# Gate logits between two transposes, a split ranking, and expert joins one chunk earlier

**Trace summary.** How to read it: one execution, slowest core, us unless ns; L and a number is a source line. 1 busy time by engine, 2 the same in 40 slices (tenths; PEclk the granted TensorE clock), 3 DMA queues, 4 the chain that set the end, 5 groups by cost and what they waited for, 6 DMA issues and landing times.

```text
span 119.3 us, 2689 instructions; the slowest of 8 cores (118.7 to 119.3 us)
## 1 busy us (share of the span) xinstructions
PE 107.9 (90%) x1080; PEld 84.3 (71%) x1080; DVE 71.4 (60%) x195; ACT 50.3 (42%) x128; POOL 29.4 (25%) x53
## 2 busy tenths in 40 slices
PE   5889789999999999898999997989888899999990
PEld 2456567777767875586897797778357678789880
DVE  0444883646471827899998179350066396697851
ACT  4045379788886024111100543129720247754300
POOL 6219994000000000795790401200003000000000
PEclk9999999999999999999999999999999999999997
DMA  3357988990000000000000000000000000000001
GB/s 55 74 104 213 298 286 296 296 333 24 8 0 0 5 5 0 0 0 5 0 3 0 0 0 0 5 0 0 0 0 0 5 3 0 0 0 0 0 0 44
DMA packets 1486, 6.16 MB, mean 52 GB/s; under 512 B 185, under 2 KB 962, under 8 KB 1346
## 3 DMA queue, kind: packets, MB, share of 16 engines
q1 hardware_dynamic: 1250, 5.80, 16.2%
q10 hardware_dynamic: 224, 0.19, 0.5%
HBM read 5.86 MB, written 0.13 MB: 50 GB/s over the span
## 4 chain that ended last, share of the span: by engine, by line
PE 67%; DVE 13%; ACT 9%; issue 5%; DMA 2%; POOL 1%; DVEq 0%; ACTq 0%; POOLq 0%
PE bank L1405 12%; PE spread L1156 5%; PE bank L1135 5%; PE spread L1175 4%; PE bank L1245 3%; PE bank L1380 3%; DMA xin<-x_in_dram 2%; PE bank L1382 2%; PE bank L1355 2%; ACT sq L527 2%; ACT prod L527 2%; PE bank L1356 2%; PE spread L1201 2%; ACT pm L481 2%; DVE nmx L750 2%
## 5 line engine op out<-in xcount | busy, mean ns | idle before, releaser
L1405 PE MATMUL bank<-idle 128*128 128x256 f32 (+3 forms) x82 | 21.1, 390 | 2.9 <-POOL idle L561 1.3
L1405 PEld LDWEIGHTS bank<-idle 128*128 128x128 f32 x82 | 14.0, 201 | 9.8 <-issue 1.9
L750 DVE TENSOR_REDUCE nmx<-bank 128x2 f32<-128x512 f32 x16 | 10.3, 686 | 7.9 <-PE bank L1143 7.9
L481 ACT ACTIVATE pm<-bank,nmx 128x256 f32<-128x256 f32 x32 | 12.6, 487 | 3.2 <-DVE nmx L750 3.2
L1156 PE MATMUL spread<-w,pm 128*128 128x128 f32 x64 | 9.1, 280 | 1.5 <-ACT pm L481 1.4
L487 ACT ACTIVATE pT<-spread 128x512 f32<-128x512 f32 x16 | 8.9, 595 | 3.3 <-PE spread L1156 3.0
L1135 PE MATMUL bank<-kT,qbd 64*64 64x256 f32 x128 | 9.6, 388 | 0.0
L1156 PEld LDWEIGHTS spread<-w,pm 128*128 128x128 f32 x64 | 6.9, 140 | 2.6 <-ACT pm L481 2.2
L604 POOL TENSOR_TENSOR rs_b<-ve_b,expo 128x1 f32<-128x1 f32 x2 | 1.1, 558 | 28.8 <-DVE ve_b L796 28.3
L1143 PEld LDWEIGHTS bank<-tkw,qr 64*64 64x64 f32 x128 | 5.0, 133 | 1.9
L1175 PE MATMUL spread<-pT,tv 128*64 128x128 f32 x64 | 5.9, 286 | 0.0
(11 more groups left out here) (288 smaller groups left out, 236.7 us busy)
## 6 DMA issues: line engine op xcount, KB each, us to landing
w<-wpack_dram SPq DMA_DIRECT2D x1, 3944.0 KB, 16.0
tv<-rel_v_rows_dram SPq DMA_DIRECT2D x1, 736.0 KB, 7.0
r<-rpack_dram SPq DMA_DIRECT2D x1, 264.0 KB, 7.4
w<-wpack_dram SPq DMA_DIRECT2D x1, 263.0 KB, 4.0
r<-rpack_dram SPq DMA_DIRECT2D x1, 136.0 KB, 5.2
out_dram<-xo SPq DMA_DIRECT2D x2, 64.0 KB, 1.6
w<-wpack_dram SPq DMA_DIRECT2D x1, 125.0 KB, 3.7
w<-wpack_dram ACTq DMA_DIRECT2D x1, 125.0 KB, 4.3
```

Source lines behind the costliest of these rows:

```text
L481: a = act.activation(pm[:, s % 2, c, j], score_banks[s % 2][c][:, j * S:(j + 1) * S], exp, bias=nmx[:, i:i + 1])
L750: v.tensor_reduce(nmx[:, i:i + 2], score_banks[n % 2][c][:].rearrange("p (j k) -> p j k", j=2), AX_X, ALU.max, negate=True).then_inc(max_r ...
L1405: mm(bank_[:, 0:cols], idle[:, 0:P], idle[:, 0:cols], start=True, stop=True)
```

**Timings so far.**

| what | before |
|---|---|
| time, median of 3 runs | 123.68 us (123.37 to 123.86) |
| the profiled execution's own time | 121.14 us |
| its span, slowest core | 119.3 us (118.7 to 119.3 over the cores) |
| TensorE busy | 107.9 us, 90% |
| VectorE busy | 71.4 us, 60% |
| ScalarE busy | 50.3 us, 42% |
| chain that ended last | PE 67%, VectorE 13%, ScalarE 9%, issue 5% |

**Task.**

```python
def _L1_ffn_ref(x, gate_w, gate_b, w1, b1, w3, b3, w2, b2, sw1, sb1, sw3, sb3, sw2, sb2):
    D, H, E, K = 128, 176, 8, 2
    xf = x.reshape(-1, D)
    scores = jax.nn.softmax(xf @ gate_w.T, axis=-1)
    biased = scores + gate_b
    _, idx = lax.top_k(biased, K)
    w = jnp.take_along_axis(scores, idx, axis=-1)
    rw = jnp.zeros((T, E)).at[jnp.arange(T)[:, None], idx].add(w)
    h = silu((einsum('td,edh->teh', xf, w1) + b1) * (einsum('td,edh->teh', xf, w3) + b3))
    y = einsum('te,ted->td', rw, einsum('teh,ehd->ted', h, w2) + b2)
    return y + _expert(xf, sw1, sb1, sw3, sb3, sw2, sb2)
...
x = x + _L1_ffn_ref(_layernorm(x), ...)
```

**Patch.** Three parts. The gate logits of each half are taken right after that half's transpose has been copied out (`picks4`), and two idle products around the transposes go. The ranking is cut in two after the biased scores: the product of chunk 0 stands ahead of the first three steps, that of chunk 1 ahead of the last three. The transpose of the weights and every join of two experts stand one chunk earlier in the list; since the list is that of all engines, the sums on VectorE and the copy on ScalarE move with them.

```diff
 SECOND = ...
-             ("norm4", FIRST), ("out3", LAST), ("norm4", LAST), ("scale4", 0), ("turn4", FIRST), ("turn4", LAST)])
-LATE = once("route", "rank") + [("chunk", n) for n in range(6)] + once("turn_rw")
+             ("norm4", FIRST), ("out3", LAST), ("norm4", LAST), ("scale4", 0), ("turn4", FIRST), ("picks4", FIRST), ("turn4", LAST), ("picks4", LAST)])
+LATE = (once("route", "rank") + [("chunk", 0), ("order", FIRST), ("chunk", 1), ("order", LAST)]
+        + [("chunk", n) for n in range(2, 5)] + once("turn_rw"))
 for _p in range(NP):
-    LATE += [("chunk", n) for n in range(6 + 3 * _p, min(9 + 3 * _p, NCH + 2))] + [("join", _p)]
+    LATE += [("chunk", n) for n in range(5 + 3 * _p, min(8 + 3 * _p, NCH + 2))] + [("join", _p)]
 LATE += [("join", NP)]
 # VectorE
                 elif name == "route":
-                    dve.wait_ge(r_ps, 1)
+                    dve.wait_ge(r_ps, C)
...
                     v.tensor_tensor(bi[:], sc[:], rbc("gate_b", C), ALU.add).then_inc(sc_steps, 1)
+                elif name == "order":
                     dve.wait_ge(sc_steps, 4)
...
-                    v.tensor_tensor(above[:], others, mine, ALU.is_gt)
-                    v.tensor_tensor(tied[:], others, mine, ALU.is_equal).then_inc(sc_steps, 1)
-                    dve.wait_ge(sc_steps, 5)
-                    v.tensor_tensor(tied[:], tied[:], view(w, W_AT["earlier"][0], [[0, C], [NE, NE], [1, NE]]), ALU.mult).then_inc(sc_steps, 1)
+                    if n == FIRST:
+                        v.tensor_tensor(above[:], others, mine, ALU.is_gt)
+                        v.tensor_tensor(tied[:], others, mine, ALU.is_equal).then_inc(sc_steps, 1)
+                        dve.wait_ge(sc_steps, 5)
+                        v.tensor_tensor(tied[:], tied[:], view(w, W_AT["earlier"][0], [[0, C], [NE, NE], [1, NE]]), ALU.mult).then_inc(sc_steps, 1)
+                        return
 # TensorE
                 elif name == "turn4":
                     if n == FIRST:
-                        stay_warm(bank[1], 256, (x3_ready, 1), (ln_d, 3), (x3_ready, 2), (ln_d, 5))
-                        stay_warm(bank[1], 128, (ln_d, 6))
-                    else:
-                        stay_warm(bank[1], 128, (xfT_ps, 1))
+                        stay_warm(bank[1], 256, (x3_ready, 1), (ln_d, 3), (x3_ready, 2))
+                        stay_warm(bank[1], 128, (ln_d, 5))
...
-                elif name == "route":
-                    pe.wait_ge(xfT_ready, 2)
-                    for c in range(C):
-                        a = mm(late_bank("route", 0)[:, c * NE:(c + 1) * NE], chunk(xfT, c), wc("gateT"), start=True, stop=True)
-                    a.then_inc(r_ps, 1)
+                elif name == "picks4":
+                    pe.wait_ge(xfT_ready, nth(n))
+                    mm(late_bank("route", 0)[:, n * NE:(n + 1) * NE], chunk(xfT, n), wc("gateT"), start=True, stop=True).then_inc(r_ps, 1)
```

**Estimate beforehand.** TensorE, almost gapless in the late stage, waits in its joins for closings of the ScalarE-VectorE loop; a 0.5 us earlier front and the split are given back by earlier joins, about +0.2 us: 123.9 us, 8 in 10 between 123.2 and 124.5.

**Effect.** New time over old: 1.0226, so slower.

The changed kernel takes 124.83 us (median of 6 runs, 124.5 to 126.41) against 123.53 us for the kernel before (6 runs, 121.28 to 125.26). It is slower by 2.3%: ratio 1.0226, 95% interval 1.0153 to 1.0299. One remark is needed to read that number: the comparison sets runs aside when one die runs at a lower clock than the other, and in the changed kernel all eight cores ran at a lower clock alike, so that its runs counted and the clock is part of the 2.3%.

The account below looks back on a forecast made before the run.

Parts of the forecast that it names:

- the sum: Late stage: gains of front and split against what the earlier joins give back, about +0.2 us, no change.
- a way to slower: Late stage: clock 0.84 in the new gap, joins 2 and 3 half as long again, 125.6 us; slower by over 0.5%: 0.23.
- the new gap: TensorE ahead of join 2: done with chunk 12 at 109.6, it idles 0.9 us until chunk 11's closing.
- The front: Around the last transposes: fewer idle products and logits by half start ranking and chunk 0 0.5 us earlier.
- The split: Ranking on VectorE: chunk 0's product at 95.45 instead of 97.59, no bank waits, first closing 98.55 instead of 99.95.
- The early joins: Late TensorE: join 0 starts 1.2 us earlier, chunks 8 and 11 stand behind joins, join 3 at 112.3 against 112.02.

Follow-up runs that it names:

- the run on zeros: The changed kernel in its whole order, with zeros as moving operand of every late W1, W3 and W2 product: 123.32 us, ratio 1.0043.

**Why the prediction was wrong.**

The prediction was 123.9 us, 123.2 to 124.5, no change most likely; measured were 124.83 us and 2.3% slower. Two of its steps failed: it held TensorE's full clock through the last stage, and it put the cost of the earlier joins too low.

In what follows a chunk is 128 hidden units of the experts, a closing is VectorE's last step on two chunks, and a join is the W2 products of two experts, which wait for closings.

*Main cause.* The measured loss is for the larger part a lower granted clock of TensorE; that the change brought this clock about is not shown. In the first comparison all eight cores of the changed kernel had a mean clock of 0.961 to 0.967 in each of six runs, at a median of 122.6 us a core; in the profiled one they were granted 0.81 from 99.5 to 100.5 us on. The same program in a later set of runs kept the full clock on 72 of 80 cores and took 120.0 us there, and 122.7 us on the 8 that fell: 2.7 us for the clock, within one kernel. The rest is the new order: 120.0 against 119.2 us for the kernel before at full clock on the same chip, 0.8 us. That later set gave a ratio of 1.0052 (1.0011 to 1.0092) and a median of 123.64 us. The latter lies in the range forecast, but not because the sum was right: it had +0.2 us for what was +0.8.

*Where the prediction failed: the clock.* It held the full clock for the whole late stage, and named a lower clock only as a way to slower that would begin in the new gap ahead of a join and cost 1.7 us. The clock fell in another place and for longer: in the middle of gapless chunk products, ahead of the first new wait, and to the end of the products. The 0.84 that the prediction gave for the tail of before was a mean over 115.0 to 119.3 us, in part at full clock: the windows there have 1.00 up to 117 us, 0.98 up to 118 and 0.50 up to 119, after TensorE's last product at 116.6. The 0.81 of the changed kernel is another level and came without idleness. A fall for idleness was also what I first took it for, since the change drops two idle products and moves a third. With these put back, half the cores of the changed kernel still fell (28 of 56).

*What makes the clock fall* is not settled. It falls in the kernel before as well (8 of 56 cores on one chip, 4 of 144 on the other), in every variant that ran on real data, for two neighbouring cores together, and where the traces show it at 98.5 to 100.5 us, whatever the front, the split or the joins. On the first of those chips each variant had it on a larger share of cores than before (18 of 48 at the least), on the second the changed kernel on 8 of 80. This may mean that something in the change raises the odds. A denser order of the products alone does not account for that: the kernel before with only its idle products taken off, whose late products stand in the old order, had it on 18 of 48 too. The counts are few, cores fall by pairs, and the chip of the first comparison is not known. With zeros as data no core of 80 fell. The Trainium skill, page "TensorE: Matmul & The Clock Gate", section "Part 1: The HAM clock gate", tells of a peak-current limiter that takes a die to 13/16 of the clock when several of its cores run dense products, and that zeros do not trip. The level (0.81 against 13/16 = 0.8125) agrees, and the run on zeros does not speak against it. That the whole die falls does not hold here: with the split and the early joins alone, one pair of cores of a die had a mean clock of 0.96 and the other of 1.00. Nor do real products on all eight cores always bring it: the repeat of the change kept the full clock on 72 of 80.

*The front: right in kind, too large.* The step was that logits taken by half and fewer idle products let the ranking start earlier. I took 0.5 us; the ranking started 0.28 us earlier (94.22 against 94.50), and the front alone on the kernel before gave 0.3 us. The first transpose moved by 0.38 us as forecast, but the second could move only from 93.22 to 93.12: it stands behind the first half's logits, which start at 92.88, and its source is ready at 92.92.

*The split: right.* With the ranking cut in two, VectorE's product of chunk 0 need not wait for all of it. That product went from 97.59 to 95.69, no chunk waited for a bank, and the first closing came 1.2 us earlier (1.4 forecast; the missing 0.2 is the front's). The split alone was not run: at full clock front and split together gave 0.8 us and the front alone 0.3, which leaves about 0.5 for the split.

*The early joins: right in kind, mis-sized.* The step was that joins one chunk earlier make TensorE wait for closings and start later chunks too late. The sum had waits of 0.6 us ahead of join 0 and 0.9 ahead of join 2, and chunks 8 and 11 starved behind joins. At full clock the waits are 0.55 and 0.91 us, and the loop between ScalarE and VectorE (tanh, copy, product, closing) stretches from 2.2 to 3.25 and 3.46 us a pair. Join 3 started at 112.76 instead of the 112.3 forecast: 0.2 of that is chunk 0 (94.0 for the 93.8 forecast), 0.1 more came up in the loop, whose fifth closing was forecast to end at 110.5 and ended at 110.8, and 0.14 is the time from there to the start of join 2 (110.93), which the sum left out. The sum was +0.2 us, and with the clock equal it was +0.8. With the joins put back and all else of the change kept, the kernel took 118.4 us a core, 1.6 us less than the change and 0.8 less than before, ratio 0.9875 (0.9764 to 0.9987). So front and split gained 0.8 us and the early joins gave back twice that.

**What to carry to other kernels.**

An early start of a consumer on the bounding engine pays only if it does not push the producers of the next round behind it: moving the joins up one chunk won 0.15 us at the first join and lost 1.65 us at the fourth. When two traces differ, compare the granted clock core by core first, and then spans of cores at equal clock; here that split 3.4 us (119.2 to 122.6) into 2.6 for the clock and 0.8 for the order. A comparison in which one kernel has the lower clock on all cores and the other has not says little about the order of the work until both are run again and their cores sorted by clock.

**What the runs showed of the hardware.**

The granted clock has a level of 0.81 beside 1.00 and 0.50, and it can hold for single pairs of cores of a die: in one execution cores 0, 1, 6 and 7 had a mean of 0.96 and cores 2 to 5 of 1.00. It was worth 2.4 to 3.0 us a core in each of the seven kernels that showed it at both clocks, of some 17 us of products after it. Single cores also took about 2 us more at full clock in every kernel, for instance core 0 at 122.0 us and core 2 at 121.6 us beside 119.8 to 120.0 in the repeat of the change. In that run the two lose their time in the first stage, ahead of all that the change touches: a pair of 128x256 products took 0.63 us on core 1 (begun at 7.00 us) and 1.06 on core 0 (begun at 7.86). Core 0 then begins the last stage 2.2 us behind core 1 (chunk 0 at 95.96 against 93.79). The granted clock is 1.00 there on both, so the reason stays open. The slowest core sets the time: in the later set 14 of 18 runs of before and 8 of 10 of the change had such a late core, so that times of whole runs show less of the clock than spans of cores.
